# Self-attention by pairs of heads on two row halves, all four batches written out, inside a decoder layer

### What is the reference?

```python
def attn(x, wq, wk_down, wv_down, wk_up, wv_up, wo):      # 8 heads of 128, 2 key groups, latent size 32
    q = (x @ wq).reshape(Bq, Tq, N_KV, N_REP, HEAD_DIM)
    k_lat = (x @ wk_down).reshape(Bq, Tq, N_KV, D_LAT)
    v_lat = (x @ wv_down).reshape(Bq, Tq, N_KV, D_LAT)
    k = einsum('bkhl,ld->bkhd', k_lat, wk_up); v = einsum('bkhl,ld->bkhd', v_lat, wv_up)
    scores = einsum('bqhrd,bkhd->bhrqk', q, k) * HEAD_DIM ** -0.5
    scores = where(causal, scores, finfo.min)
    y = einsum('bhrqk,bkhd->bqhrd', softmax(scores), v)
    return y.reshape(Bq, Tq, -1) @ wo

x = layernorm(x + attn(x, ...))
x = layernorm(x + cross_attn(ctx, x, ...))     # 16 heads of 64; keys and values from [ctx, x], queries from x
x = layernorm(x + moe(x, ...))                 # 8 experts, top 2, capacity 640, GELU
```

### Which lines change?

Heads are worked on in pairs. One product now makes the queries of two heads, head 0 on rows 0 to 63 and head 1 on rows 64 to 127: `q_two` holds the high part twice for each head, `q_row` the low part and the row of the maximum. `k_two` holds the keys' high and low part, `k_one` the high part and the row of ones. The first scores take one product per head and tile of queries (high part of q only), the second scores two, the two heads' products standing next to each other on their row halves. The masks remain products with the identity, one per head and tile, now after the products of two tiles. Maxima and exponentials take both heads in one instruction, and PSUM is two pairs of banks for the maxima, the projections and the turns (`mx`) and two for the scores and everything else (`sc`). ScalarE copies the denominators and outputs out of PSUM and takes both halves of the value projection (before, VectorE had one). All loops over batches are written out. Beside that, the first cross-attention weights are loaded at the end of the self-attention, the output projection of batch 0 is made at the end of the cross-attention, and GpSimd clears four buffers fewer in the setup.

```diff
-            pool.memset(C["aq_hi"][:].bitcast(F32), 0.0).then_inc(consts, 1)
-            pool.memset(C["aq_lo"][:].bitcast(F32), 0.0).then_inc(consts, 1)
-            pool.memset(C["wk_hi"][:].bitcast(F32), 0.0).then_inc(consts, 1)
-            pool.memset(C["wk_lo"][:].bitcast(F32), 0.0).then_inc(consts, 1)
-            pool.wait_ge(consts, 13)
+            pool.wait_ge(consts, 9)
...
+        mx = [m.pb(f"mxs{k}", [P, 2, T]) for k in range(2)]
+        sc = [m.pb(f"scs{k}", [P, 2, T]) for k in range(2)]
+
+        q_ps, k_ps, t_ps, x_ps, v_ps = mx[0][:, 0, :], mx[0][:, 1, :], mx[1][:, 0, :], mx[1][:, 1, :], mx[1][:, 1, 0:NT * KVS * DL]
+        den_ps, o_ps, tail_ps = sc[0][:, 0, :], sc[0][:, 1, :], [sc[1][:, 0, :], sc[1][:, 1, :]]
...
-            def max_scores(i, h):
-                g = h // REP
-
-                low.now(pe, i, 4 + h)
-                for name, tiles in (("ma", (0, 1)), ("mb", (2,)), ("mc", (3,))):
-                    o = begin(i, f"{name}{h}")
-                    for t in tiles:
-                        n = max(256, P * (t + 1))
-                        o0 = 256 * t if t < 2 else 0
-                        pe.matmul(o[:, o0:o0 + n], qop[0:SHIFT_ROW, h % 4, t * P:(t + 1) * P],
-                                  kop[0:SHIFT_ROW, g, 0:n], start=True, stop=False)
-                        last = pe.matmul(o[:, o0 + t * P:o0 + (t + 1) * P], C["ident_b"][:], C["mask"][:],
-                                         start=False, stop=True)
+            def query(p):
+
+                if p:
+                    maxed.now(pe, p - 1, 3)
+                x_low.now(pe, p // PB, 1)
+                q_done.done(three(q_ps, C["aq_hi"][:, p % PB, :], C["aq_lo"][:, p % PB, :], xT_hi[:], xT_lo[:]))
...
+            def max_scores(p, units):
+
+                g = p % PB // 2
+                for i in units:
+                    t = NT - 1 - i
+                    if i == 0:
+                        q_low.now(pe, p, 1)
+                        k_low.now(pe, p // 2, 2)
+                    elif i == 1:
+                        if p:
+                            row_in.now(pe, p - 1, 2)
+                        if p == 0:
+                            x_kept.now(pe, 0, 1)
+                        elif p >= 2 and (p - 2) % PB == 0:
+                            v_kept_low.now(pe, (p - 2) // PB, 1)
+                        elif p >= 2 and (p - 2) % PB == 1 and (p - 2) // PB + 1 < B:
+                            x_kept.now(pe, (p - 2) // PB + 1, 1)
+                    else:
+                        maxed.now(pe, p, i - 1)
+                    n = max(256, P * (t + 1))
+                    for h in range(2):
+                        pe.matmul(mx[i % 2][:, h, 0:n], q_two[p % 2][half[h], t * P:(t + 1) * P], k_two[half[h], g, 0:n],
+                                  start=True, stop=False)
+                for i in units:
+                    t = NT - 1 - i
+                    for h in range(2):
+                        last = pe.matmul(mx[i % 2][:, h, t * P:(t + 1) * P], C["ident_b"][:], C["mask"][:], start=False, stop=True)
+                    m_done.done(last)
+
+            def max_row(p):
+
+                maxed.now(pe, p, NT)
+                for t in range(NT):
+                    last = pe.transpose(t_ps[:, t * P:(t + 1) * P], nmax[:, t, :], C["ident"][:])
+                t_done.done(last)
+            def scores(p, j):
+
...
+                for h in range(2):
+                    pe.matmul(sc[j % 2][:, h, 0:n], k_two[half[h], g, j * P:(j + 1) * P], q_two[p % 2][half[h], j * P:T],
                               start=True, stop=False)
+                for h in range(2):
+                    pe.matmul(sc[j % 2][:, h, 0:n], k_one[half[h], g, j * P:(j + 1) * P], q_row[p % 2][half[h], j * P:T],
+                              start=False, stop=False)
+
+            def mask_scores(*tiles):
+                for j in tiles:
+                    for h in range(2):
+                        last = pe.matmul(sc[j % 2][:, h, 0:P], C["ident_b"][:], C["maskT"][:], start=False, stop=True)
+                    s_done.done(last)
...
+            def step(p):
+                b, r = divmod(p, PB)
+                more = p + 1 < N
+                if more:
+                    max_scores(p + 1, (0, 1))
+                scores(p, 0)
+                scores(p, 1)
+                mask_scores(0, 1)
+                if more:
+                    max_scores(p + 1, (2, 3))
+                scores(p, 2)
+                scores(p, 3)
+                mask_scores(2, 3)
+                if p + 2 < N:
+                    query(p + 2)
+                if r == 0:
+                    keys(p // 2 + 1)
+                    if b:
+                        output_rows(b - 1)
+                    max_row(p + 1)
+                    values_low(b)
+                elif r == 1:
+                    max_row(p + 1)
+                    if b + 1 < B:
+                        turn_x(b + 1)
+                    denominators(p // 2)
+                    if b:
+                        turn_inputs(b - 1)
+                    values(p // 2)
+                elif r == 2:
+                    if b + 1 < B:
+                        keys(p // 2 + 1)
+                    max_row(p + 1)
+                    if b:
+                        project_values(b - 1, range(KC // 2))
+                else:
+                    if more:
+                        max_row(p + 1)
+                    denominators(p // 2)
+                    values(p // 2)
+                    if b:
+                        project_values(b - 1, range(KC // 2, KC))
+
...
+            def keys(g):
+                k_done.now(act, g, 1)
+                if g >= KVS:
+                    s_done.now(act, 2 * (g - KVS) + 1, NT)
+                k_high.done(act.activation(k_two[:, g % KVS, :], k_ps, ACT.Copy))
+                for h in range(2):
+                    rows = slice(2 * DL * h, 2 * DL * h + DL)
+                    k_high.done(act.activation(k_one[rows, g % KVS, :], k_ps[rows, :], ACT.Copy))
...
+            def row(p):
+
+                t_done.now(act, p, 1)
+                q_low.now(act, p, 1)
+                for h in range(2):
+                    rows = slice(2 * DL * h + DL, 2 * DL * (h + 1))
+                    row_in.done(act.activation(q_row[p % 2][rows, :], t_ps[rows, :], ACT.Copy))
+
...
+            def step(p):
+                b, r = divmod(p, PB)
                 for j in range(NT):
+                    exponentials(p, j)
+                if p + 2 < N:
+                    query(p + 2)
+                if r == 0:
+                    keys(p // 2 + 1)
+                    row(p + 1)
+                elif r == 1:
+                    row(p + 1)
+                    if b + 1 < B:
+                        inputs_turned(b + 1)
+                    den_copy(p // 2)
+                    if b:
+                        inputs_high(b - 1)
+                    o_copy(p // 2)
+                elif r == 2:
+                    if b + 1 < B:
+                        keys(p // 2 + 1)
+                    row(p + 1)
+                    if b:
+                        values_out(b - 1, range(KC // 2))
+                else:
+                    if p + 1 < N:
+                        row(p + 1)
+                    den_copy(p // 2)
+                    o_copy(p // 2)
+                    if b:
+                        values_out(b - 1, range(KC // 2, KC))
+                if p < 3:
+                    if p == 0:
+                        act.wait_ge(C["loaded"], 16 * 8)
+                    split_top(p)
+
+            inputs_turned(0)
+            keys(0)
+            query(0)
+            query(1)
+            row(0)
...
+            def maxima(p):
+
+                if p:
+                    t_done.now(dve, p - 1, 1)
+                for i in range(NT):
+                    t = NT - 1 - i
+                    m_done.now(dve, p, i + 1)
+                    maxed.done(dve.tensor_reduce(nmax[:, t, DL:P:2 * DL], mx[i % 2][:, :, 0:P * (t + 1)], AX_X, ALU.max, negate=True))
...
+            pe.wait_ge(C["wout_in"], 16)
+            norm.now(pe, PAIRS - 1, 1)
+            for p in range(PAIRS):
+                if p == PAIRS // 2:
+                    den_out.before(pe, STEPS - 1, 1)
+                    denominators(STEPS - 1, 1)
+                last = pe.matmul(q_ps, C["wout"][:, p, :], C["oall"][:, p, :], start=(p == 0), stop=(p == PAIRS - 1))
+            last.then_inc(out0_done, 1)
...
+def load_pair_weights(eng, C, j, s, done):
+    eng.dma_start(f(C["w"][s][:]).rearrange("p a b c -> p (a b c)"),
+                  f(C["wpair"][bass.ds(j, 1)]).rearrange("s p a b c -> p (s a b c)")).then_inc(done, 16)
```

More of the change, by code:

```diff
@@ L71, in norm_steps @@
     return 2 * tiles + 11
[L74 to L91, removed]
 def f(ap):
@@ L141, in setup_stage, with twice @@
         combined = m.sem("combined")
+        def twice(x, c):
+            return x[:].rearrange("p r (i c l) -> p (r i) c l", i=2, c=2)[:, :, c, :]
```

(213 more changed lines are left out.)

507 lines of the change are left out of this document (200 added, 307 removed).

### Where does the old version spend its time?

The page is one execution under the profiler, slowest core; times in us unless marked ns, Lnnn a source line. Parts: engine busy times, 40 slices in busy tenths (PEclk is TensorE's granted clock), DMA queues, the critical chain, the costliest instruction groups (busy, mean ns, idle before and its releaser), DMA issues. The chain is left out here.

```text
span 1063.0 us, 17460 instructions
## 1 busy us (share of the span) xinstructions
PE 905.8 (85%) x5618; PEld 549.9 (52%) x5618; DVE 663.2 (62%) x1154; ACT 456.3 (43%) x687; POOL 484.3 (46%) x284
## 2 busy tenths in 40 slices
PE   4888888888748999999999999999999969269950
PEld 3556555664535555555555555555555525147740
DVE  1647475665646787877787878778777636412215
ACT  1544333533313556455565565555555503123310
POOL 4000000000002686776777877877768712715441
PEclk9989898998976999999999999999999979569985
DMA  7790220300341101101011011011110110114314
GB/s 208 176 205 1 69 84 13 115 24 26 115 149 50 50 26 49 43 31 49 25 49 49 25 49 49 25 49 30 44 49 25 35 39 18 52 39 125 112 34 119
DMA packets 78744, 67.11 MB, mean 63 GB/s; under 512 B 5174, under 2 KB 65710, under 8 KB 78588
## 3 DMA queue, kind: packets, MB, share of 16 engines
q1 hardware_dynamic: 73148, 60.12, 20.0%
q0 software_dynamic: 2880, 5.59, 1.6%
q10 hardware_dynamic: 2688, 1.05, 0.4%
HBM read 35.59 MB, written 27.90 MB: 60 GB/s over the span
## 5 line engine op out<-in xcount | busy, mean ns | idle before, releaser
L969 POOL TENSOR_TENSOR psum<-psum,probsx 128x1024 f32<-128x1024 f32 (+1 forms) x128 | 313.5, 2449 | 11.1
L1165 DVE TENSOR_REDUCE halves<-mx 128x2 f32<-128x668 f32 x256 | 212.5, 851 | 79.0 <-PE mx L1012 76.2
L1119 ACT ACTIVATE probsx<-sc 128x1024 f32<-128x1024 f32 x192 | 196.5, 1025 | 54.5 <-PE sc L1044 44.6
L1053 PE MATMUL sc<-probsx,v 128*64 128x512 f32 x768 | 178.7, 600 | 2.0 <-ACT probsx L1119 1.2
L969 POOL TENSOR_TENSOR psum<-probsx 128x1024 f32<-128x1024 f32 x32 | 76.7, 2398 | 134.4 <-ACT probsx L1119 134.4
L1173 DVE RECIPROCAL rdenx<-denx 128x512 f32<-128x512 f32 x32 | 107.3, 3353 | 30.0 <-ACT denx L1129 30.0
L1053 PEld LDWEIGHTS sc<-probsx,v 128*64 128x64 f32 x768 | 50.3, 136 | 108.9 <-issue 83.6
L452 POOL DMA_DIRECT2D cs<-in_ctx x4 | 2.2, 554 | 226.5 <-DVE cn L339 218.2
L1012 PE MATMUL mx<-k_hi,q_hi 64*128 64x334 f32 x512 | 85.5, 348 | 2.2 <-ACT k_hi L1108 0.8
L1038 PE MATMUL sc<-q_hi,k_hi 64*128 64x512 f32 x384 | 86.3, 445 | 0.4 <-ACT probsx L1119 0.4
L1042 PE MATMUL sc<-q_hi,k_lo 64*128 64x512 f32 x384 | 76.1, 391 | 0.0
(11 more groups left out here) (223 smaller groups left out, 1563.3 us busy)
## 6 DMA issues: line engine op xcount, KB each, us to landing
v<-vals SPq DMA_DIRECT2D x32, 384.0 KB, 3.1
vals<-vout SPq DMA_DIRECT2D x20, 512.0 KB, 3.3
w<-wpair SPq DMA_DIRECT2D x32, 256.0 KB, 3.1
xslots<-empty SPq DMA_DIRECT2D x16, 325.0 KB
xe<-xslots SPq DMA_DIRECT2D x8, 325.0 KB, 3.2
yrows<-zero SPq DMA_DIRECT2D x4, 512.0 KB
wf<-in_L_ffn_c_fc SPq DMA_DIRECT2D x8, 256.0 KB, 3.5
wp<-in_L_ffn_c_proj SPq DMA_DIRECT2D x8, 256.0 KB, 3.8
```

The lines of the kernel that those rows point to most:

```text
L969: summed.done(pool.tensor_tensor(psum[s][0:n, :, :], probs[0:n, :, 0, :] if c == 1 else psum[s][0:n, :, :], probs[0:n, :, c, :], ALU.add))
L1053: last = pe.matmul(o_ps[h * DH:(h + 1) * DH, :], v[s][:, c, h * DH:(h + 1) * DH], probs[:, h, c, :], start=(c == 0), stop=(c == KC - 1))
L1119: expd.done(act.activation(probs[0:rows, :, c, :], sc[c % 2][0:rows, :, :], ACT.Exp, scale=CROSS_SCALE))
L1165: maxed.done(dve.tensor_reduce(halves[:, k, t, :], mx[k][:, :, 0:HALF], AX_X, ALU.max, negate=True))
```

### What were the times without the change?

| | us |
|---|---|
| time, median of 3 runs | 1062.89 (1061.29 to 1064.64) |
| the profiled execution: time; span | 1064.48; 1063.0 |
| PE, DVE, ACT, POOL busy | 905.8, 663.2, 456.3, 484.3 |
| mean granted TensorE clock | 0.931 |
| from 90 to 290 us: PE, DVE, ACT busy | 171.99, 123.51, 81.74 |
| from 290 to 340 us: PE, DVE, ACT busy | 32.16, 27.64, 10.79 |
| cross-attention, 420 to 800 us: PE, DVE, ACT busy | 379.43, 301.73, 217.97 |

### What was expected?

A chain of waits, not TensorE, was to bound the self-attention: pairs 32 us, other work 20 with 5 hidden, copies 7, about 54 a batch. Savings of 34 us plus about 4 later led to 1025 us, range 1000 to 1054.

### Did it help?

New time over old: 0.9694, so faster.

The kernel took 1031.11 us (median of 4 runs, 1025.99 to 1032.99) beside 1062.58 before: ratio 0.9694, 95% interval 0.9656 to 0.9733, 31.5 us less. The profiled execution, 1025.99 us with a span of 1024.2, is the fastest of the four, so where traces are compared the stages differ by more than the medians do.

The account below looks back on a forecast made before the run.

Parts of the forecast that it names:

- the batches were forecast to bring 34 us: Self-attention: four batches save some 42 us, cut to 34 for the first batch and what the chain leaves out.
- the later stages 4: After the self-attention: the earlier weights and the output projection of batch 0 bring about 4 us more.
- The 10.5 us forecast for a batch: Self-attention: a batch falls from 64.5 us to about 54.
- A chain of waits will hold it, not TensorE: Self-attention pair: row copies, products, masks, reductions and handing over set some 8 us; TensorE's work alone about 5.
- the 8 forecast: Self-attention: some 8 us for a pair from turned row to turned row, 32 us for four pairs.
- The masks stay at 16 for each pair.: Self-attention: the number of masks for a pair of heads does not change, while projections, first scores and turned rows halve.
- The base of 64.5 us for a batch: Self-attention before the change: time of one batch, taken as (214.1 - 20.7)/3.
- not 5: Self-attention after the change: a pair would take about 5 us by TensorE's work alone.
- not 11.1: Self-attention before the change: 11.1 us for a pair, where one head without other work takes 5.55.
- the 5.55 us for a head: Self-attention before the change: one head without other work takes 193.50 - 187.95 = 5.55 us, eight 44.4.
- The 7 us that the sum charged a batch for ScalarE's additional copies: Self-attention batch: 7 us for copies of keys, denominators, outputs and the other half of the values.
- The 1075 us of the slower way: Self-attention: no other work hidden, each pair waits 11 us, ScalarE and VectorE in series; about 1075 us, slower 0.07.

### Why was the prediction right, and where it was wrong?

The forecast of 1025 us (1000 to 1054) held: the kernel took 1031.11 beside 1062.58, 31.5 us less. But it came out of a wrong mechanism and two errors that partly cancelled: the batches were forecast to bring 34 us and brought about 24.5, the later stages 4 and brought at least 7. The 10.5 us forecast for a batch lie close to the 10.9 us that batch 2 gained; since the chain they came from did not hold, that is luck.

**Main cause.** TensorE has less to do in the self-attention. In a steady batch (batch 2, which has both neighbours beside it) its busy time fell from 59.48 us to 49.65 and the batch from 68.50 to 57.56. Half of the queries, first scores and turned maxima are gone, and the second scores' masks, grouped behind two tiles, fell from 12.51 us to 4.81 in two batches. With the queries, first score products and turns made twice the kernel took 1042.19 us, with only the second scores' masks put back behind each tile 1038.14 (in its trace most of that rise lies in batch 0, and 2.6 us in batches 1 and 2), and with both 1058.17: 27.1 us more than after the change, which is somewhat more than the self-attention had gained. In that last run TensorE was as busy in batch 2 as before the change (59.61 us), and 7.3 of the 10.9 us were back. So by that trace TensorE's work carries about two thirds of a steady batch's gain; the last third is time in which it is not busy, and no run takes it apart. The fewer and longer instructions of VectorE and ScalarE are not it: with one head in each reduction and exponential again the kernel took 1033.79 us, 2.7 more. Not tested by themselves are the new use of the PSUM banks, the written-out loops and the earlier loading of the first cross-attention weights.

**"A chain of waits will hold it, not TensorE": this step failed.** The chain was counted from the row copies through two products, the masks and four reductions to the next turn, and the links that the trace shows by themselves were sized well (the row copy 0.589 us, the first reduction 1.225, forecast at 0.59 and 1.2), but TensorE fills the waits with the projections, denominators and values of other steps, and was 86% busy in batch 2, beside 87% before. More work for TensorE made the kernel slower, as told above. When each tile's first-score masks were put right behind its own products, so that the first reduction no longer had to wait for the row copies, the kernel took 1030.56 us, no less; but the same edit cost TensorE 3.4 us more of masks and products in two batches, so a small gain could be hidden there. The chain shows in batch 0, which has no earlier batch's work beside it: from turn to turn its first two pairs took 9.6 and 10.2 us, the next two 14.9 and 14.6, not the 8 forecast. Rows of the last, from 68.89 to 83.53 us, after the change:

```profile
72.24 3.35 DVE L852 RECIPROCAL rden<-den 128x512 f32<-128x512 f32 x1
72.36 1.11 PE L525 MATMUL mxs<-k_two,q_two 64*128 64x512 f32 x4 [2.87 <-DVE k_two L825]
73.40 0.61 PE L530 MATMUL mxs<-mask,ident_b 128*128 128x128 bf16 x4
...
76.24 1.22 DVE L864 TENSOR_TENSOR wv_lo<-ckv,wv_hi 128x1024 fp32r<-128x1024 f32 x1
77.48 2.09 DVE L840 TENSOR_REDUCE nmax<-mxs 128x2 f32<-128x1024 f32 x2
78.77 0.58 PE L525 MATMUL mxs<-k_two,q_two 64*128 64x256 f32 x2 [2.42 <-DVE nmax L840]
```

TensorE waited 2.87 us for the low part of the keys. The first scores were then masked by 74.0 us, but the reductions began at 77.48, behind VectorE's reciprocal and two more instructions, and TensorE waited another 2.42 us for them.

**"The masks stay at 16 for each pair."** The number was right, the price was not looked at: the second scores' masks, one between two full-height products, cost 0.20 us each on average before (0.32 in the clearest rows), and four in a row take 0.33 us together now. That fall, from 12.51 to 4.81 us in two batches, is the largest single item, and it was not in the sum.

**The base of 64.5 us for a batch** was the mean from batch 0 to batch 3, and batch 0 has no earlier batch's tail beside it: it took 56.5 us (31.59 to 88.08), the steady ones 68.6. So 10.5 us were forecast to be saved on 64.5, and 10.9 were saved on 68.5 in batch 2. The four batches are not alike: batch 0 saved 7.1 us, of which 2.6 went into a later start, and batch 3 with the tail took 94.2 us before and 93.9 after, though half a value projection (about 5 us) that came earlier before is now in it. A pair's own products came to 6.0 us (the sum of queries, first and second scores with masks and turns, 48.2 us for 8 pairs), not 5, and those of two heads before to 8.5, not 11.1, since the 5.55 us for a head held waits (0.97 us of marked idle time). The 7 us that the sum charged a batch for ScalarE's additional copies were too much: ScalarE's busy time in batch 2 rose by 3.1 us, and nothing shows that the batch waited for them. The 1075 us of the slower way are not added up in the prediction; its own terms, four pairs of 11 us, 20 of other work and 7 of copies, give 71 us a batch and about 1085.

**The clock fell, and was not in the sum.** The mean granted clock of the steady batches fell from 0.95 to 0.90. One wait shows a place where it does. The timeline of PE after the change:

```profile
158.77 0.49 PE L525 MATMUL mxs<-k_two,q_two 64*128 64x512 f32 x2 [0.24 <-DVE k_two L825]
162.22 0.69 PE L525 MATMUL mxs<-k_two,q_two 64*128 64x384 f32 x2 [2.95 <-DVE vlat L846]
...
163.38 0.80 PE L566 MATMUL scs<-q_two,k_two 64*128 64x512 f32 x2
163.97 0.63 PE L569 MATMUL scs<-q_row,k_one 64*128 64x512 f32 x2
164.39 0.52 PE L566 MATMUL scs<-q_two,k_two 64*128 64x384 f32 x2
```

and the view by stretches there:

```profile
157.00:160.00 3.00, 2.02 (x17) 1.60 (x15) 2.62 (x6) 1.36 (x3) 0.00 (x0) 1.00 0.00 0
160.00:163.00 3.00, 0.78 (x4) 0.48 (x5) 1.86 (x13) 0.00 (x0) 0.00 (x0) 0.60 0.01 3
163.00:166.00 3.00, 3.00 (x18) 1.98 (x18) 2.09 (x2) 0.34 (x1) 0.00 (x0) 0.50 0.00 0
166.00:169.00 3.00, 3.00 (x25) 2.33 (x24) 1.02 (x2) 2.26 (x5) 0.00 (x0) 0.76 0.00 0
```

The second tile of first scores needs the PSUM bank from which VectorE copies the value latents, and VectorE does the batch's sums and moments first. TensorE waits 2.95 us in the middle of the batch, and then runs at 1.2 GHz: the row products of 512 columns step by 163.97 to 164.39, 0.42 us, where they stepped by 0.23 at 150.41. The wait was not taken away in a run, so its price is not measured.

**The later stages were forecast at 4 us and brought more.** With the output projection of batch 0 put back into the closing stage the kernel took 1038.06 us, so that alone is worth 7.0. The stretch from the last value product of the cross-attention to the first sum of the closing stage was 22.75 us and is 12.85: the projection's 16 products took 9.79 us before, behind a pause of 6.21 us and in a stretch with a mean clock of 0.70, and now take 7.40 us in times in which TensorE had waited for GpSimd's sums and the last reciprocal. So the self-attention and the earlier weights gave about 31.5 - 7.0 = 24.5 us, where 34 had been forecast for the batches.

### What carries over to other kernels?

Before calling a chain of waits the limit, look whether the engine with the most work has other steps' work to put into the waits; if it is as full after as before, its work is the sum to make. Count changes between kinds of products, not only the products: small ones between large ones are cheaper in a row. And take the period of a pipelined loop from its middle, not from its mean with the first pass, between two landmarks that hold the same work in both kernels.

### What was not expected of the hardware?

More work for TensorE can cost less than it is: with queries, first score products and turns made twice, 14.06 us of added products in two batches lengthened them by 6.05, with the mean granted clock at 0.94 instead of 0.90. But in a kernel that also had the second scores' masks back behind each tile the clock was 0.89, and the same doubling cost 20.0 us (1058.17 - 1038.14) in all, not 11.1.

The price of a mask depends on its neighbours. Between second-score products of 128 rows the next product started 0.18 to 0.38 us after most masks before the change, on average 0.23; between first-score products of 96 rows in the same kernel it started 0.04 us after nearly all of them. It is not only a shift between product and mask: a second-score product of 384 columns and its mask took 0.46 us together (166.70 to 167.16), the first-score ones 0.30:

```profile
169.56 0.42 PE L535 MATMUL ring<-kop,qop 96*128 96x384 f32 x1
169.82 0.23 PE L537 MATMUL ring<-mask,ident_b 128*128 128x128 bf16 x1
169.86 0.48 PE L535 MATMUL ring<-kop,qop 96*128 96x512 f32 x1
```

No run here tells why.
